# Linear attention over 16 images: from one image after another to overlapped images, one divisor per head, the layer norm moved inside

**Trace summary.** How to read it: one execution, slowest core, us unless ns; L and a number is a source line. 1 busy time by engine, 2 the same in 40 slices (tenths; PEclk the granted TensorE clock), 3 DMA queues, 4 the chain that set the end, 5 groups by cost and what they waited for, 6 DMA issues and landing times. The chain is left out here.

```text
span 19035.1 us, 191324 instructions
## 1 busy us (share of the span) xinstructions
PE 14005.5 (74%) x60900; PEld 8776.3 (46%) x60900; DVE 12242.0 (64%) x14820; ACT 4775.6 (25%) x7426; POOL 10360.0 (54%) x10839
## 2 busy tenths in 40 slices
PE   5777767776777777677767777776777578889776
PEld 3455445443544454454435444544544334444364
DVE  2235774676567557746765675577467778888824
ACT  2422222222222222222222222222222232222313
POOL 0037776777777677767777776777677510000101
PEclk9877776776777677767767776777677689989856
DMA  1012332232223223322322232233223200000000
GB/s 36 20 31 66 87 90 57 72 95 74 60 77 97 61 68 88 90 56 73 92 73 61 78 96 60 68 86 90 56 72 93 74 8 0 0 0 0 5 2 14
DMA packets 791717, 1107.09 MB, mean 58 GB/s; under 512 B 479744, under 2 KB 587489, under 8 KB 789933
## 3 DMA queue, kind: packets, MB, share of 16 engines
q0 software_dynamic: 440320, 864.71, 16.1%
q1 hardware_dynamic: 350472, 231.19, 5.2%
HBM read 1048.16 MB, written 49.00 MB: 58 GB/s over the span
## 5 line engine op out<-in xcount | busy, mean ns | idle before, releaser
L1152 POOL DMA_INDIRECT def_patches<-def2a_table,def_index x3136 | 2990.4, 954 | 1127.7 <-issue 923.3
L1152 POOL DMA_INDIRECT def_patches<-def2b_table,def_index x3136 | 2973.5, 948 | 996.7 <-issue 939.4
L1798 DVE TENSOR_TENSOR def_patches<-def_patches,def_sums_ps 128x1344 f32<-128x1344 f32 (+3 forms) x1408 | 1974.7, 1402 | 2374.0 <-DMA def_patches<-def1b_table,def_index 762.2
L1294 PE MATMUL pre_ps<-pre_work,attn_value 128*32 128x128 f32 x18432 | 3257.1, 336 | 0.0
L1800 DVE TENSOR_REDUCE def_sums_ps<-def_patches 128x336 f32<-128x1344 f32 (+3 forms) x1408 | 3094.5, 2198 | 48.5
L1294 PEld LDWEIGHTS pre_ps<-pre_work,attn_value 128*32 128x32 f32 x18432 | 2270.8, 135 | 777.0 <-issue 562.2
L1539 ACT ACTIVATE pre_work<-pre_ps 128x512 f32<-128x512 f32 x2304 | 1375.8, 597 | 4301.6 <-PE pre_ps L1284 4266.4
L1284 PE MATMUL pre_ps<-ident,pre_work 128*128 128x128 f32 x9216 | 2027.9, 359 | 560.6 <-ACT pre_work L1532 531.4
L1458 PE MATMUL def_wide_ps<-def_off_w,def_image 128*128 128x98 f32 (+4 forms) x12640 | 2298.2, 318 | 3.6 <-ACT def_image L1592 3.6
L1271 PE MATMUL pre_ps<-attn_turned 64*128 64x512 bf16 x2304 | 865.9, 463 | 1850.6 <-DVE attn_low L1705 1614.5
L1705 DVE CUSTOM_DVE_ANT_0 pre_logits<-pre_ps,attn_bias 128x1024 f32<-128x1024 f32 x1152 | 1410.6, 1224 | 1179.4 <-PE pre_ps L1271 749.5
(11 more groups left out here) (306 smaller groups left out, 14959.8 us busy)
## 6 DMA issues: line engine op xcount, KB each, us to landing
attn_bias<-bias_windows SPq DMA_DIRECT2D x576, 240.0 KB
def_patches<-def2a_table,def_index POOLq DMA_INDIRECT x3136
def_patches<-def2b_table,def_index POOLq DMA_INDIRECT x3136
def_patches<-def1a_table,def_index POOLq DMA_INDIRECT x1600
def_patches<-def1b_table,def_index POOLq DMA_INDIRECT x1600
def_patches<-def0a_table,def_index POOLq DMA_INDIRECT x576
def_patches<-def0b_table,def_index POOLq DMA_INDIRECT x576
def_stage<-mid_normed SPq DMA_DIRECT2D x34, 256.0 KB
```

The costliest lines, as they stand in the source:

```text
L1152: nc.gpsimd.indirect_dma_start(patches[:, n % BUFFERS, (t - first) * s.patch:(t - first + 1) * s.patch], None, v.table[:], bass.IndirectOf ...
L1294: last = nc.tensor.matmul(back[lane:lane + LANE, t * P:t * P + P], value[:, at, h, :], probs_t[:, i % 2, at * P:at * P + P], start=(at == ...
L1798: step.then(v_.tensor_tensor(corners, corners, over(shares, one), ALU.mult))
```

**Starting point.**

| what | value |
|---|---|
| median of three executions | 19036.23 us |
| the profiled execution's own time | 19036.89 us |
| its span, first to last instruction | 19035.1 us |
| TensorE busy | 14005.5 us (74%) |
| VectorE busy | 12242.0 us (64%) |
| GpSimd busy | 10360.0 us (54%) |
| ScalarE busy | 4775.6 us (25%) |
| mean granted TensorE clock | 0.753 of full speed |
| linear attention, from its first staging copy to its last addition | 15490 to 17858 us |

**Task.**

```python
def _L2_conv_ref(x, w_qkv, w_dw, w_pw, w_proj):
    ...
    qkv = _conv2d(x, w_qkv)                                    # 768 channels, 32 heads of 8 for q, k, v
    agg = _conv2d(qkv, w_dw, groups=3 * td, pad=SCALE // 2)    # 5 x 5, each channel by itself
    agg = _conv2d(agg, w_pw, groups=3 * HEADS)
    ms = jnp.concatenate([qkv, agg], axis=1)
    ...
    q = jax.nn.relu(q)
    k = jax.nn.relu(k)
    v = jnp.pad(v, ((0, 0), (0, 0), (0, 0), (0, 1)), constant_values=1.0)
    kv = jnp.einsum('bgnd,bgne->bgde', k, v)
    out = jnp.einsum('bgnd,bgde->bgne', q, kv)
    out = out[..., :-1] / (out[..., -1:] + EPS)
    out = out.transpose(0, 1, 3, 2).reshape(B, -1, H, W)
    return _conv2d(out, w_proj)
...
x = x + _L2_conv_ref(_ln_c(x), L2_conv_w_qkv, L2_conv_w_dw, L2_conv_w_pw, L2_conv_w_proj)
...
t = t + _L2_ffn_ref(_ln_t(t), L2_ffn_Wr, L2_ffn_br, L2_ffn_W1, L2_ffn_b1, L2_ffn_W2, L2_ffn_b2, L2_ffn_gamma, L2_ffn_beta)
```

**Patch.** The hardware loop becomes a sequence written out over the images in which the heads, divisor, projection and addition of image b-1 stand between the pixel tiles of image b on TensorE, and between the filter taps on VectorE. The divisor is made once per head and pixel: 64 rows for each half of the image instead of 512, so one reciprocal of 128 x 512 per image instead of eight; a product with a 0/1 matrix spreads it to the channels, and the queries are multiplied by it ahead of the numerator. The projection is folded into the head matrices (four turns and four small products per image), so that numerator and projection become one product per block and half. The image's result is returned to pixel tiles by four turns instead of eight. The layer norm of an image (mean, variance, scaling) is done two images behind on VectorE and ScalarE, and the separate norm before these experts is left out. The raw queries get a second buffer; the multiplied queries overwrite the queries. Of the diff's removed lines only the first is shown, as the others are in the kernel above; of the added ones, the order and the new functions.

```diff
-    layer_norm(k, f"{name}_norm", k.state, k.normed, LN_EPS)
+    if layer != 2:
+        layer_norm(k, f"{name}_norm", k.state, k.normed, LN_EPS)
...
+        in_turn("points0", 0, 2)
+        for b in range(B + 1):
+            for what, count, of in (("points1", 2, b), ("tile0", 2, b), ("heads", 1, b - 1), ("queries", 4, b - 1),
+                                    ("tile1", 2, b), ("fold", 1, b - 1), ("points2", 2, b), ("tile2", 2, b),
+                                    ("tile3", 2, b), ("spread0", 4, b - 1), ("tile4", 2, b), ("spread1", 4, b - 1),
+                                    ("tile5", 2, b), ("tile6", 2, b), ("back", 1, b - 1), ("tile7", 2, b),
+                                    ("points0", 2, b + 1), ("keys", 2, b), ("sums", 2, b)):
+                if 0 <= of < B:
+                    in_turn(what, of, count)
...
+            def turn_heads(b):
+                pe.wait_ge(*masked.at(2 * (b + 1)))
+                to = fill("heads", b, 0, heads_taken.at(b + 1))
+                for blk in range(blocks):
+                    last = nc.tensor.transpose(to[:, blk * P:blk * P + P], heads[:, blk, :], c["ident"][:])
+                last.then_inc(heads_turned.sem, 1)
...
+            def fold(b):
+                pe.wait_ge(*heads_taken.at(b + 1))
+                to = fill("fold", b, 0, folded_taken.at(b + 1))
+                for blk in range(blocks):
+                    last = nc.tensor.matmul(to[:, blk * C:blk * C + C], heads[:, blk, :], proj[:, blk, :],
+                                            start=True, stop=True)
+                last.then_inc(folded.sem, 1)
+            def divide(b):
+                pe.wait_ge(*q_taken.at(4 * (b + 1)))
+                if b >= 1:
+                    pe.wait_ge(*divisor_taken.at(b))
+                for half in range(2):
+                    for blk in range(blocks):
+                        last = nc.tensor.matmul(divisor_ps[half * C:half * C + C, :], key_sums[:, blk, :],
+                                                query(b, blk, half), start=(blk == 0), stop=(blk == blocks - 1))
+                last.then_inc(divisor_ready.sem, 1)
+            def spread(b, of):
+                pe.wait_ge(*inverted.at(b + 1))
+                for n in of:
                     blk, half = divmod(n, 2)
+                    nc.tensor.matmul(fill(f"spread{n // 4}", b, n % 4, weighted.at(spreads * b + n + 1)), spread_w[half * C:half * C + C, blk, :],
+                                     divisor[half * C:half * C + C, :],
+                                     start=True, stop=True).then_inc(spread_ready.sem, 1)
+            def project(b, of):
+                for n in of:
                     blk, half = divmod(n, 2)
+                    if n == 0:
+                        pe.wait_ge(*folded_taken.at(b + 1))
+                        if b >= 1:
+                            pe.wait_ge(*result_taken.at(b))
+                    pe.wait_ge(*weighted.at(spreads * b + n + 1))
+                    last = nc.tensor.matmul(result_ps[half * C:half * C + C, :], out_w[:, blk, :], query(b, blk, half),
+                                            start=(blk == 0), stop=(blk == blocks - 1))
+                if of[-1] == spreads - 1:
+                    last.then_inc(result_ready.sem, 1)
+            def give_back(b):
+                pe.wait_ge(*result_taken.at(b + 1))
+                to = fill("back", b, 0, added.at(b + 1))
+                for j in range(TILES // 2):
+                    last = nc.tensor.transpose(to[:, j * P:j * P + P], result[:, j * P:j * P + P], c["ident"][:])
+                last.then_inc(returned.sem, 1)
+            turn(0)
+            points(0, 0)
+            for b in range(B + 1):
+                live, past = b < B, b >= 1
+                if live:
+                    points(b, 1)
+                    tile(b, 0)
+                if past:
+                    turn_heads(b - 1)
+                    more_queries(b - 1)
+                if live:
+                    tile(b, 1)
+                if past:
+                    fold(b - 1)
+                    divide(b - 1)
+                if live:
+                    points(b, 2)
+                    tile(b, 2)
+                    tile(b, 3)
+                if past:
+                    spread(b - 1, range(0, 4))
+                if live:
+                    tile(b, 4)
+                if past:
+                    spread(b - 1, range(4, 8))
+                    project(b - 1, range(0, 4))
+                if live:
+                    tile(b, 5)
+                if past:
+                    project(b - 1, range(4, 8))
+                if b + 1 < B:
+                    turn(b + 1)
+                if live:
+                    tile(b, 6)
+                if past:
+                    give_back(b - 1)
+                if live:
+                    tile(b, 7)
+                if b + 1 < B:
+                    points(b + 1, 0)
+                if live:
+                    more_keys(b)
+                    sum_heads(b)
...
+            def mask_heads(b):
+                for n in range(2):
+                    dve.wait_ge(*sums_ready.at(2 * b + n + 1))
+                    if b >= 1 and n == 0:
+                        dve.wait_ge(*heads_turned.at(b))
+                        dve.wait_ge(*divisor_ready.at(b))
+                    source = bank("sums", b, n)[:, 0:2 * (P + 1)].rearrange("p (i c) -> p i c", i=2)
+                    of = slice(2 * n, 2 * n + 2)
+                    v.tensor_tensor(key_sums[:, of, :], over(source[:, :, P], C), head_of[:, of, :], ALU.mult)
+                    v.tensor_tensor(heads[:, of, :], source[:, :, 0:P], mask[:].to_broadcast([P, 2, P]),
+                                    ALU.mult).then_inc(masked.sem, 1)
+            def finish_norm(b, part):
+                if part == 0:
+                    dve.wait_ge(*squared.at(b + 1))
+                    step.then(v.tensor_reduce(var[:], squares[:], AX, ALU.add))
+                    v.tensor_scalar(var[:], var[:], 1.0 / C, LN_EPS, ALU.mult, ALU.add).then_inc(variance.sem, 1)
+                else:
+                    one = k.normed[:, tiles(b), :]
+                    dve.wait_ge(*deviation.at(b + 1))
+                    step.then(v.reciprocal(inverse[:], dev[:]))
+                    v.tensor_tensor(one, one, over(inverse[:], C), ALU.mult).then_inc(scaled.sem, 1)
+            def invert(b):
+                dve.wait_ge(*divisor_taken.at(b + 1))
+                v.reciprocal(divisor[:], divisor[:]).then_inc(inverted.sem, 1)
+            def weigh(b, of):
+                for n in of:
+                    blk, half = divmod(n, 2)
+                    dve.wait_ge(*spread_ready.at(spreads * b + n + 1))
+                    one = query(b, blk, half)
+                    v.tensor_tensor(one, one, bank(f"spread{n // 4}", b, n % 4), ALU.mult).then_inc(weighted.sem, 1)
+            def join(b):
+                one, of_state = k.normed[:, tiles(b), :], k.state[:, tiles(b), :]
+                dve.wait_ge(*returned.at(b + 1))
+                v.tensor_tensor(by_half(of_state),
+                                bank("back", b).rearrange("p (t h c) -> p h t c", t=TILES // 2, c=C),
+                                by_half(of_state), ALU.add).then_inc(added.sem, 1)
+                dve.wait_ge(*added.at(b + 1))
+                step.then(v.tensor_reduce(mean[:], of_state, AX, ALU.add))
+                step.then(v.tensor_scalar(mean[:], mean[:], 1.0 / C, None, ALU.mult))
+                v.tensor_tensor(one, of_state, over(mean[:], C), ALU.subtract).then_inc(centred.sem, 1)
+            for b in range(B + 2):
+                past, older = 1 <= b <= B, b >= 2
                 for i, chunk in enumerate(VECTOR_CHUNKS):
+                    if b < B:
+                        dve.wait_ge(*point_taken.at(point_units * b + 2 * i + 2))
+                        if b >= 1:
+                            dve.wait_ge(*(keys_ready.at(2 * b) if i == 0 else q_ready.at(4 * (b - 1) + 2 * i)))
                     to = depthwise[:, i].rearrange("p (h w) -> p h w", w=W)
                     for n in range(taps):
                         y, x = divmod(n, SIDE5)
                         pixels = wide[:, i, y:y + H, x:x + W]
                         weight = depth[:, y * 2 * X_PAIRS + x, chunk:chunk + 1]
+                        if b < B:
+                            if n == 0:
+                                total = v.tensor_scalar(to, pixels, weight, None, ALU.mult)
+                            else:
+                                total = v.scalar_tensor_tensor(to, pixels, weight, to, ALU.mult, ALU.add)
+                            if n < taps - 1:
+                                step.then(total)
+                            else:
+                                total.then_inc(summed.sem, 1)
+                        if (i, n) == (0, 3) and past:
+                            mask_heads(b - 1)
+                        if (i, n) == (0, 8) and older:
```

(264 more changed lines are left out.)

124 lines of the change are left out of this document (40 added, 84 removed).

**Predicted.** TensorE was to bound each image at 127.5 us; sixteen give 2040, plus 50 is 2090 against 2368, saving 278. With the separate norm's 39 that is 317 saved: 18720 us predicted, range 18650 to 18810.

**Effect.** New time over old: 0.9739, so faster.

The changed kernel takes 18548.83 us (median of four, 18516.07 to 18554.1) against 19035.62, ratio 0.9739, 95% interval 0.9727 to 0.9751: 487 us saved where 317 were forecast, and outside the range. In the traces the stage, from its first staging copy to the last scaling of the norm, takes 1908.7 us (15470.4 to 17379.1) instead of 2406.7 (15490.4 to 17897.1): 498 us.

A forecast was written before the change was run, and what follows sets the result against it.

The forecast's parts named there:

- TensorE becomes the limit: In the overlapped image stage, VectorE's work falls to 108 us per image, so TensorE's larger work sets the image's time.
- the wide products keep their price: On TensorE, wide products stay 24 per image, so 131.1 busy us at 0.92 become 120.6 at full clock.
- clock: TensorE over an image: granted 0.92 before the change, taken as full clock (1.00) after it.
- hand-overs: Waits between engines that remain, chiefly at the image's edge where the image tile is refilled: 5 us added per image.
- fill and drain: Filling and draining the pipeline over the sixteen images: an estimated 50 us added once to the stage.
- the norm costs nothing inside: The separate norm, 39 us with TensorE idle, goes; its work joins VectorE's images, the last image's in the drain.
- The slow side: Fixed-order waits between three engines interlock, TensorE runs at 0.71: 173 us per image, 19450 us; slower by over 0.2%: 0.02.

**Why the time fell by more than predicted.**

**Main cause.** In the linear attention each image took 148.0 us, of which some 45 were a serial tail: eight divisions on VectorE, the projection, the addition and the turn of the next image. Overlapped with the next image's filters and key tiles, and with one division instead of eight, an image takes 117.7 us in the mean, and TensorE is busy for 116.71 of the 119.25 us of one of the longer ones. With the images put back one after another, the single division and the cheaper products kept, the kernel took 18809.13 us (0.9871 of before, where the whole change gives 0.9739) and the stage 251 us more. With seven divisions per image put back on VectorE in 14 images, overlap kept, it took 18849.4 (0.9897) and the stage 308 us more. Neither part gives the 498 us of the stage alone, and as the two losses add up to more than 498, they are no separate shares of it.

**Right: TensorE becomes the limit.** I had VectorE at 108 us an image and TensorE above it. The trace has 107.79 and 116.71, and with ten taps of a filter left out, 12.9 us an image off VectorE, the stage stayed at 1905.7 us against 1908.7 (the kernel at 18541.68).

**Wrong: the wide products keep their price.** This is the step that failed, and the largest term of the miss, 16 x 9.4 = 150 us. I had reasoned that 24 wide products an image remain 24, so that TensorE's 131.1 busy us at 0.92 become 120.6 at full clock, and 122.6 with the small products. It is 116.71 x 0.97 = 113.2, that is 9.4 less. The new products are not what the old ones were: the spread reads 64 rows, the divisor and the projection fill 64 columns of output, and the spread and the projection alternate between the two halves, so two run at once. Eight instructions of the projection take 1.87 us from their start to that of the next product; with the order changed to one half after the other and nothing else, 3.57, and the spread's 3.44 instead of about 2.2. That is 5.9 us an image, and the stage grew by 62 us (not 95, as TensorE then kept a higher clock, 0.98 against 0.96). The divisor's sixteen instructions, half by half already, took 5.35 us from 16432.01 to 16437.36 where sixteen in a row at the 0.43 us of one would take 6.9: another 1.5. So 7.4 of the 9.4 us are accounted for. The other 2 are not shown by any run. They do not lie in the conversion by the clock: taken stretch by stretch, the old image from 16534.77 on is 11.03 busy us at a clock of 0.54 (to 16545.8), 110.03 at 1.00 (to 16668.6) and 10.07 at 0.50 (to 16682.67), which is 121.0 in place of 120.6. They may lie in the old tail's small groups, where four instructions took 1.99 us and two 1.07, and not 0.43 each as in a longer row.

The Trainium skill, in "TensorE: Matmul & The Clock Gate", Part 3 (Packing small matmuls — row/col tiling), says that products placed on different parts of the array run at the same time, and "TensorEngine Tiling (Array Packing)", Overview, gives up to 2x for 64 rows or columns. The trace agrees: 3.57 / 1.87 = 1.91. The start of each operand's rows and of the output was in the diff, so this could have been read before.

**Mis-sized: clock, hand-overs, fill and drain.** I took full clock; over an image of 119.25 us it is 0.97, which costs 116.71 - 113.2 = 3.5 us. For hand-overs I added 5 us; TensorE waits 2.2 an image, 1.54 for the placed image and 0.69 for the last keys. For fill and drain I took 50 us; it is 1908.7 - 16 x 117.7 = 25.5, as the first image has no older one beside it and takes 97.6 us from filter start to filter start, and the drain behind the last filter is 35.3. So the stage came out 16 x (127.5 - 117.7) + (50 - 25.5) = 181 us shorter than I had it, and 317 + 181 = 498 us. That the hand-overs and the fill were too dear as well made the miss larger, and the lower clock made it smaller.

**Right: the norm costs nothing inside.** The separate norm held TensorE idle for 39 us. Its work now lies in VectorE's 107.79 us, under TensorE's, and the last image's in the drain. No run put the norm back by itself.

**The slow side did not come, but it was near.** I had named interlocking waits as the way to a slower kernel. With VectorE's work raised by 23.4 us an image, as seven divisions among the taps of its third filter, 22.0 of them went into the period, and TensorE waited 22.6 us for VectorE's addition at a bank they share. The margin is not the 9 us between VectorE's 108 us of work and TensorE's 117: in the changed kernel VectorE's addition ends 0.9 us before TensorE starts the product into that bank, so work added just ahead of the addition goes into the period almost in full.

**What to carry to other kernels.**

When the order of images is opened up, add up each engine's work at the clock of a dense stretch and let the largest set the period, but look also at the ring of buffers: one shared bank can tie both engines into one chain as soon as the other engine has more work. How much more it can take is read at that hand-over (0.9 us here) and not from the totals. For small products read the start partitions of operands and outputs: neighbours on different halves of the array cost about half here, 1.87 us in place of 3.57 for a group of the projection. An order that alternates gave that in full; the divisor's, half by half, gave part of it (5.35 us where 6.9 would be due).

**What the runs showed of the hardware that was not expected.**

The pairing of products also reaches past program order. By the records, the fifth instruction of the divisor's first half and the first of its second half, four later in the program, start together at 16433.78. So the later one does not wait for the three between them (16434.21 to 16435.06); the 5.35 us of the whole group bear it out.

TensorE's clock fell at the edge of every image of the changed kernel, behind an idle time of 1.54 us that followed some 100 us of work almost without a gap (100.82 busy us of 101 in one image), and it was up again sooner in some images than in others. The first two groups of products behind the wait took 2.52 and 3.12 us in one image and 2.64 and 3.78 in another. Over the key sums that follow, it was granted 1.00 in the one and 0.77, a mix of its levels of 1.2 and 2.4 GHz, in the other, and the same 64 instructions took 7.41 and 9.51 us. This makes the two periods, 116.4 and 119.25 us, of a kernel that does the same work in every image.

```profile
16398.20:16405.70 7.50, 7.47 (x65) 7.35 (x66) 5.83 (x8) 5.29 (x6) 0.00 (x0) 1.00 0.00 0
...
17225.10:17234.70 9.60, 9.55 (x65) 9.43 (x65) 4.71 (x6) 5.29 (x7) 0.00 (x0) 0.77 0.00 0
```

The idle time alone does not decide it. With the order of the spread and the projection changed, one image had the same wait of 1.54 us ahead of the same two groups at 16460.65, and they took 1.98 and 2.05 us at a granted clock of 1.00. What decides it stays open.
